# Attention steps taken two at a time, with eight filler matmuls per batch

**Trace summary.** One profiled execution on the slowest core, in us unless ns is written; L12 is line 12 of the kernel. 1 busy time (PEld: TensorE's weight loads), 2 busy tenths in 40 slices (PEclk: granted clock), 3 DMA queues, 4 the chain that ended last, 5 costly groups with the idle time before them and its releaser, 6 DMA issues.

```text
span 3198.8 us, 36932 instructions; the slowest of 8 cores (3187.1 to 3198.8 us)
## 1 busy us (share of the span) xinstructions
PE 3125.7 (98%) x14592; PEld 1329.2 (42%) x14592; DVE 535.0 (17%) x839; ACT 943.4 (29%) x1420; POOL 150.5 (5%) x252
## 2 busy tenths in 40 slices
PE   5999999999999989999999999999999999999999
PEld 2543333333333334444444444444444444444444
DVE  4513353353443440000000000000000000000001
ACT  3538777777776730000000000000000000000000
POOL 1210000000000000000000000000000000000000
PEclk9999999999999999999999999999999999999999
DMA  7414333333335465444444444487444444444442
GB/s 166 125 24 81 60 60 93 60 60 91 60 73 111 90 169 106 79 72 74 79 79 73 73 78 79 79 196 156 83 79 73 73 78 79 75 72 78 79 96 79
DMA packets 80279, 279.32 MB, mean 87 GB/s; under 512 B 8304, under 2 KB 28912, under 8 KB 59632
## 3 DMA queue, kind: packets, MB, share of 16 engines
q0 software_dynamic: 36192, 192.95, 35.2%
q1 hardware_dynamic: 43920, 84.01, 8.4%
HBM read 436.31 MB, written 33.55 MB: 147 GB/s over the span
## 4 chain that ended last, share of the span: by engine, by line
PE 95%; DMA 3%; DVE 1%; issue 1%; ACT 0%; SPq 0%; POOL 0%; DVEq 0%; ACTq 0%; POOLq 0%
PE PS L680 62%; PE PS L167 21%; PE PS L593 6%; PE PS L569 5%; DMA Wv<-Wv 1%; DMA xin<-xk 1%; DMA acc_d<-AC 1%; DMA AC<-xT 1%; PE PS L305 0%; DVE CB L606 0%; DVE st L280 0%; ACT eT L581 0%; DVE st L281 0%; DVE DN L537 0%; ACT TH L444 0%
## 5 line engine op out<-in xcount | busy, mean ns | idle before, releaser
L680 PE MATMUL PS<-HBa,WB 128*128 128x512 bf16 x4608 | 995.2, 379 | 2.7 <-ACT HBa L692 2.7
L680 PE MATMUL PS<-HBb,WB 128*128 128x512 bf16 x4608 | 995.0, 379 | 2.7 <-ACT HBb L692 2.7
L581 ACT ACTIVATE eT<-PS,p 128x512 bf16<-128x512 f32 x972 | 620.1, 685 | 199.8 <-PE PS L569 195.2
L680 PEld LDWEIGHTS PS<-HBa,WB 128*128 128x128 bf16 x4608 | 450.8, 98 | 547.3 <-issue 4.4
L680 PEld LDWEIGHTS PS<-HBb,WB 128*128 128x128 bf16 x4608 | 450.7, 98 | 546.9 <-issue 3.6
L167 PE MATMUL PS<-XN,W 128*128 128x512 bf16 x2048 | 607.5, 383 | 12.3 <-DVE AC L485 7.8
L705 DVE SCALAR_TENSOR_TENSOR UO<-PS,cv,UO 128x512 f32<-128x512 f32 x32 | 24.0, 751 | 1958.3 <-PE PS L680 1850.2
L692 ACT ACTIVATE HBa<-PS,cv 128x1024 bf16<-128x1024 f32 x64 | 71.3, 1114 | 926.3 <-PE PS L680 926.3
L692 ACT ACTIVATE HBb<-PS,cv 128x1024 bf16<-128x1024 f32 x64 | 71.3, 1114 | 800.3 <-PE PS L680 800.3
L593 PE MATMUL PS<-eT,V 128*128 128x512 bf16 x972 | 296.6, 379 | 3.9 <-DVE CB L606 3.4
L167 PEld LDWEIGHTS PS<-XN,W 128*128 128x128 bf16 x2048 | 161.4, 98 | 250.2 <-issue 125.0
(11 more groups left out here) (51 smaller groups left out, 692.1 us busy)
## 6 DMA issues: line engine op xcount, KB each, us to landing
WB<-h1sl POOLq DMA_DIRECT2D x64, 1024.0 KB, 8.2
WB<-h2sl POOLq DMA_DIRECT2D x64, 1024.0 KB, 8.2
W<-w POOLq DMA_DIRECT2D x64, 512.0 KB, 5.4
xin<-xk SPq DMA_DIRECT2D x32, 512.0 KB, 5.6
h_d<-HO SPq DMA_DIRECT2D x128, 128.0 KB, 3.9
WB<-w3sl POOLq DMA_DIRECT2D x16, 1024.0 KB, 8.3
AC<-xT SPq DMA_DIRECT2D x32, 256.0 KB, 3.3
acc_d<-AC SPq DMA_DIRECT2D x32, 256.0 KB, 3.5
```

The source lines that it names most:

```text
L581: t = bank_free[bank] = ACT.do(lambda e, bank=bank, slot=slot, h=h: e.activation(eT[slot][:, :], BK[bank], AF.Exp, bias=p2[:, h * 32 + kt: ...
L680: f = lambda e, o=o, W=W, c=c, n=n, src=src: e.matmul(o, W[:, c, :], src[:, c, n * 512:(n + 1) * 512], start=(c == 0), stop=(c == 31))
```

**Starting point.**

| | us |
|---|---|
| median of 3 runs | 3200.52 (3199.27 to 3202.97) |
| the profiled execution: time | 3200.35 |
| its span, slowest core | 3198.8 |
| TensorE busy, whole span | 3125.7 (98%) |
| ScalarE busy, whole span | 943.4 (29%) |
| ScalarE busy in 100 us of attention (700 to 800) | 79.11 |
| TensorE busy there | 100.00 |
| one tanh of the fillers on ScalarE (L444, mean) | 0.688 |

**Computes.**

```python
xn = _layernorm(x, axis=-1)
# attention: 16 heads of 64, slopes alibi_slopes(16), S = 4096
q, k, v = (split_heads(xn @ W + b) for W, b in ((Wq, bq), (Wk, bk), (Wv, bv)))
scores = jnp.einsum('bhqd,bhkd->bhqk', q, k) * scale + (slope[h] * (pos_k - pos_q))
attn = jax.nn.softmax(scores, axis=-1)
ctx = jnp.einsum('bhqk,bhkd->bhqd', attn, v)
a = merge_heads(ctx) @ Wo + bo
# feed-forward: ternary weights, a scale per output; 1024 -> 4096 -> 4096 -> 4096 -> 1024
h = _silu(_tlin(xn, w1_w, w1_s)) * _tlin(xn, w2_w, w2_s)
h = gelu(_tlin(h, h1_w, h1_s)); h = gelu(_tlin(h, h2_w, h2_s))   # exact gelu
x = x + a + _tlin(h, w3_w, w3_s)
```

**Modification.** QK of two steps is issued together (a batch; the last batch of a group of key tiles may hold one step). A batch then takes four fillers, AV of the first step of the batch before, two fillers, AV of its second step and two more fillers. QK has four banks, the fillers two and after attention six; there are eight tiles for exponentials, and one denominator tile in place of two.

```diff
-RESERVE = 80
...
-    eT = [sb(f"eT{i}", [128, 512], BF16, DYN_AT + 1024 * i) for i in range(6)]
+    eT = [sb(f"eT{i}", [128, 512], BF16, DYN_AT + 1024 * i if i < 6 else 47104 + 1024 * (i - 6)) for i in range(8)]
-    DN = [sb(f"DN{i}", [128, 512], F32, 45056 + 2048 * i) for i in range(2)]
+    DN = sb("DN", [128, 512], F32, 45056)
...
-    f_bank = deque([5, 6, 7])
+    f_bank = deque([6, 7])
...
-    events = []
+    batches = []
     for qc in range(4):
         for P in PAIR_ORDER:
-            for kt in range(PK0[P], NKT):
-                events.append((qc, P, kt))
-    rate = (2048 + 192 - RESERVE) / len(events)
-    s_bank = deque([0, 1, 2])
+            for kt in range(PK0[P], NKT, 2):
+                batches.append([(qc, P, k) for k in range(kt, min(kt + 2, NKT))])
+    s_bank = deque([0, 1, 2, 5])
     n_e = [0]
-    t_av = [None] * 6
+    t_av = [None] * 8
...
     def norm(qc, P, i, t_a, t_b):
-        DVE.wait(t_a)
-        t = DVE.do(lambda e: e.tensor_copy(DN[i][0:64, :], CA[i][64:128, :]))
+        DVE.wait(t_a, t_norm[1 - i])
+        t = DVE.do(lambda e: e.tensor_copy(DN[0:64, :], CA[i][64:128, :]))
...
-            slot = n_e[0] % 6
+            slot = n_e[0] % 8
...
-    credit = 0.0
-    prev = None
-    for ev in events:
-        cur = qk(ev)
-        credit += rate
-        k = int(credit)
-        credit -= k
-        pump((k + 1) // 2)
-        if prev is not None:
-            av(prev)
-        prev = cur
+    prev = []
+
+    def after_av(item):
+        av(item)
         norm_step()
         if wo_at:
             wo_at[0][0] -= 1
             if wo_at[0][0] == 0:
                 urgent.append(wo(wo_at.popleft()[1]))
-        pump(k // 2)
-    av(prev)
+
+    for b in batches:
+        cur = [qk(ev) for ev in b]
+        pump(4)
+        if prev:
+            after_av(prev[0])
+        pump(2)
+        if len(prev) == 2:
+            after_av(prev[1])
+        pump(2)
+        prev = cur
+    for item in prev:
+        after_av(item)
     t_attn = (PE.sem, PE.n)
     while pend:
         norm_step()
 
     last_wo = wo(3)
+    f_bank.extend([0, 1, 2, 5])
     for c in (3, 4, 5, 6):
         load_h(0, [c], t_attn)
-        pump(17)
+        pump(16)
     drain()
```

More of the change, by code:

```diff
@@ L527, in norm @@
     def norm(qc, P, i, t_a, t_b):
-        DVE.wait(t_a)
-        t = DVE.do(lambda e: e.tensor_copy(DN[i][0:64, :], CA[i][64:128, :]))
+        DVE.wait(t_a, t_norm[1 - i])
+        t = DVE.do(lambda e: e.tensor_copy(DN[0:64, :], CA[i][64:128, :]))
         yield
         DVE.wait(t_b)
-        t2 = DVE.do(lambda e: e.tensor_copy(DN[i][64:128, :], CB[i][0:64, :]))
+        t2 = DVE.do(lambda e: e.tensor_copy(DN[64:128, :], CB[i][0:64, :]))
         yield
@@ L536, in norm @@
         for c in range(4):
-            t = DVE.do(lambda e, c=c: e.reciprocal(DN[i][:, 128 * c:128 * c + 128], DN[i][:, 128 * c:128 * c + 128]))
+            t = DVE.do(lambda e, c=c: e.reciprocal(DN[:, 128 * c:128 * c + 128], DN[:, 128 * c:128 * c + 128]))
             yield
         DVE.wait(t)
-        DVE.do(lambda e: e.tensor_tensor(CA[i][0:64, :], CA[i][0:64, :], DN[i][0:64, :], ALU.mult))
-        t = DVE.do(lambda e: e.tensor_tensor(CA[i][64:128, :], CB[i][64:128, :], DN[i][64:128, :], ALU.mult))
+        DVE.do(lambda e: e.tensor_tensor(CA[i][0:64, :], CA[i][0:64, :], DN[0:64, :], ALU.mult))
+        t = DVE.do(lambda e: e.tensor_tensor(CA[i][64:128, :], CB[i][64:128, :], DN[64:128, :], ALU.mult))
         yield
```

**Effect.** Faster: a run takes 0.9% less time than it did.

The changed kernel takes 3173.6 us (median), against 3200.5 us for the kernel before: a ratio of 0.991, with an interval of 0.989 to 0.993. The profiled execution took 3175.2 us, its slowest core 3173.7 us. (The ratio leaves out one disturbed run that the median of four holds; by the ratio the gain is 28 us.)

The account below looks back on a forecast made before the run. TensorE's own instruction stream was taken to set the pace in attention, with ScalarE nearly the bound after the change. Sum: 3200.5 - 56 + 13 + 6 - 5 = 3158.5 us; predicted 3157 us, between 3138 and 3180.

Parts of the forecast that it names:

- fewer changes between the two matmul sizes: TensorE in attention: visiting QK once per batch removes 256 of 528 visits at 0.22 us each, taking 56 us off.
- The second pair at an extra cost: QK in attention: a batch's second pair might need another 0.1 us, giving back about 27 us; half, 13 us, was counted.
- ScalarE as a new bound: Attention, strongest way to slower: two banks and bunched exponentials stall TensorE 0.3 us per batch (82 us), about 3225 us.
- The charge of 6 us for new waits: Attention: tanh queues behind four exponentials and fillers have two banks, not three; new waits, output projection's included, cost 6 us.
- Six banks after attention save 5 us: After attention: six filler banks remove most of a 4.43 us wait and part of a 2.23 us one, gaining 5 us.

**Why the prediction was right, and where its terms were off.**

The forecast was 3157 us (3138 to 3180), and the kernel came in at 3173.6 us: faster, as forecast, but by 27 instead of 43 us. The mechanism was right: fewer changes of matmul size gave about 53 us. Of the smaller terms of the sum, one had the wrong sign and the others were off by 4 to 10 us.

**The main cause: fewer changes between the two matmul sizes. Right.** The prediction read a loss of 0.22 us from each visit to the 64-row QK matmuls, and took 256 of 528 visits away for 56 us. In the changed kernel a batch has 14 slots (a slot is the 0.216 us of one matmul in a row of equals) and takes 3.23 us, of which 0.21 us is lost, once per batch. With everything kept but the second pair issued on its own, the kernel took 3220.1 us, 47 us more than with the pairs together. Without TensorE's waits for other engines the attention stretch of the two differs by 51.2 us (904.3 against 853.1), 0.20 us for each of the 256 visits. So the gain is the pairing, not the alignment of the fillers with the batches and not the fourth QK bank. The Trainium skill, TensorEngine Tiling (Array Packing), section Key Properties, says that changing the tiling mode drains TensorE. The trace agrees in that time is lost at each such change, about 0.1 us on the way in (0.53 us for two matmuls that take 0.43) and 0.1 us on the way out; that it is a drain, no run shows. The AV matmuls, which also come with new weights but keep the size, lose nothing: two take 0.43 us.

**The second pair at an extra cost. Not so.** The prediction kept 13 us in hand in case the second pair did not follow the first at once. Four QK matmuls and the change back took 0.53 us, that is 2 x 0.216 + 0.10: the 13 us were not needed.

**ScalarE as a new bound. Right to dismiss.** The strongest way to a slower kernel was that ScalarE would hold TensorE up in every batch. TensorE waited 1.0 us in all for exponentials, although four of them and every other tanh, about 3.0 us, nearly fill a batch.

**The charge of 6 us for new waits. Too small.** TensorE's waits for other engines in attention grew by 7 us (median of the cores, 8.2 to 15.4) and by 10 us on the slowest cores (11.5 to 21.4). The faster pace asks for an output projection accumulation every 3.23 us. Each needs its residual tile stored and another loaded through two tiles, and a late addition keeps one of the two filler banks. Waits for these additions were 11.3 us per core (median) and over 21 us on the two slowest; before, six of eight cores had none. One of them, 12.4 us, came from three 1 MB slab loads issued 0.6 us ahead of a 256 KB residual tile: the addition that needed the tile began 14.9 us after its issue. With the slabs issued later no such wait was longer than 2.5 us and the attention stretch was 10.8 us shorter (median). The same loads are issued on all eight cores and cost five of them 8.1 us or less; why three paid more is open. With the second pair issued on its own, so with two banks at about the old pace, the waits for these additions were 2.9 us (median). How the rest of these waits divides between two banks and the two residual tiles was not tried.

**Six banks after attention save 5 us. The step that failed.** The stretch from the last AV matmul to the first large layer became 11.3 us longer (median, 55.4 against 44.1 us), although 17 of its matmuls, 3.7 us, had moved into attention: 15 us lost. The short waits did go: 128 matmuls ran in one row. But the prediction looked only at the matmuls that take a bank, not at who needs it next. Fillers and projection are 16 accumulations over six banks, so the last two of the projection fell on banks 0 and 1, which are those of the first large layer. Their residual tiles come at the pace of the transfers, and TensorE stood still for 28.2 us until the last one was added. With the same six banks in an order that put the third and fourth accumulations there, the kernel took 3154.4 us, and with the three banks of before 3160.9 us. Either shows that the loss lies in the banks and not in the loads of the large layers. The two together show that six banks can save what was forecast: in the better order the stretch took 33.9 us, against 40.3 us with three.

That the measured time sits inside the range is in part luck, because the errors partly cancel. On the slowest cores, at equal work, the pairing gave 53 us (the forecast counted 56 - 13 = 43), the waits took 10 us back (forecast 6), and the six banks another 15 us (forecast a gain of 5). Attention began 2.0 us later and the large layers took 1.6 us longer, which was not forecast. Together that is 25 us, the difference of the profiled spans, where the forecast had 42.

**What to carry to other kernels.**

Count how often the stream goes from one matmul size to another and read the price of one visit from the distance of the starts, since the busy share hides it; then group the visits. When a buffer pool is widened at the border of two stages, follow which buffers its last users hold and which the next stage takes first. When a stage gets faster, look at the transfers that it consumes: those with slack at the old pace can turn into waits at the new one.

**What the runs showed of the hardware that was not expected.**

After the 12.4 us wait in attention TensorE did not come back at full speed. The changed kernel by windows, core 7 (us, PE, PEld, DVE, ACT and POOL busy, granted clock, DMA share, GB/s):

```profile
939.90:952.90 13.00, 0.58 (x5) 0.12 (x5) 0.90 (x2) 1.84 (x3) 0.54 (x1) 0.67 0.99 169
952.90:958.10 5.20, 5.20 (x12) 1.62 (x12) 1.18 (x2) 0.59 (x1) 0.00 (x0) 0.50 1.04 228
958.10:1000.00 41.90, 41.90 (x208) 16.21 (x207) 21.94 (x33) 35.83 (x60) 1.58 (x3) 1.00 0.43 93
```

The granted clock was 0.50 for 5.2 us, the lower of its two levels (1.2 instead of 2.4 GHz), and matmuls came 0.43 us apart instead of 0.216. The 12 matmuls there took about 2.6 us more than at full clock. The same is seen behind the 28 us wait, for a shorter time: a granted clock of 0.65 from 1173 to 1178 us, about 1.7 us lost. The large layers took 2000.6 us (median) behind that wait, and 1999.1 us in the run with three banks, which does not have it. So these two waits cost about 2.6 and 1.7 us more than their own lengths.

The residual tiles suffered from their neighbours. Their loads had a median of 3.5 us to landing; the one that followed the three 1 MB loads was waited for until 14.9 us after its issue, while the 16 DMA engines were busy for 0.99 of the time.
